# Causal attention rounds with two score banks and four side banks of PSUM in place of three and three

### What is the reference?

```python
qg = q.reshape(b, t, G, HKV, K)
scores = jnp.einsum('btghk,bThk->bghtT', qg, k)
mask = jnp.tril(jnp.ones((t, t), bool))
scores = jnp.where(mask, scores, -jnp.inf) / np.float32(np.sqrt(K))
p = jax.nn.softmax(scores, axis=-1)
out = jnp.einsum('bghtT,bThv->btghv', p, v).reshape(b, t, HQ * V)
return out @ wo
```

### What does the change do?

One of the two `psO` banks is given from the scores to the side work. There are two score banks in turn and four side banks in turn. The waits and the padding follow from the two constants. No instruction is added, removed or moved to another engine.

```diff
-SCORES = 3
+SCORES = 2
 assert SPR % RING == 0 and SPR % SCORES == 0 and RING > LAG
...
-SB = 3
+SB = 4
...
-        score_banks = [psS[:, 0, 0:512], psS[:, 0, 512:1024], psO[:, 0, :]]
+        score_banks = [psS[:, 0, 0:512], psS[:, 0, 512:1024]]
         out_banks = [psS[:, 1, 0:512], psS[:, 1, 512:1024]]
-        side_banks = [psT[:, 0, :], psT[:, 1, :], psO[:, 1, :]]
+        side_banks = [psT[:, 0, :], psT[:, 1, :], psO[:, 0, :], psO[:, 1, :]]
```

### What did one profiled run look like?

How to read it: one execution, slowest core, us unless ns; L and a number is a source line. 1 busy time by engine, 2 the same in 40 slices (tenths; PEclk the granted TensorE clock), 3 DMA queues, 4 the chain that set the end, 5 groups by cost and what they waited for, 6 DMA issues and landing times.

```text
span 1309.5 us, 36076 instructions
## 1 busy us (share of the span) xinstructions
PE 1118.2 (85%) x14984; PEld 839.0 (64%) x14984; DVE 1048.1 (80%) x2168; ACT 870.7 (66%) x1508; POOL 1000.8 (76%) x795
## 2 busy tenths in 40 slices
PE   4979886899999999999999999999999997500981
PEld 2777783466776767767677776776767776500881
DVE  6587765889898898989989889888898875692665
ACT  3656572598888888888889888888888894100330
POOL 3555875599898988989899898898888996236454
PEclk8889997899999999999999999999999998555995
DMA  6250002221221311213112131121211200031793
GB/s 221 47 146 2 2 18 85 70 77 39 69 59 45 77 38 53 63 57 78 38 53 62 42 93 38 54 62 50 69 38 27 62 3 2 0 114 60 221 299 143
DMA packets 49246, 90.84 MB, mean 69 GB/s; under 512 B 8896, under 2 KB 19136, under 8 KB 48832
## 3 DMA queue, kind: packets, MB, share of 16 engines
q1 hardware_dynamic: 46128, 81.21, 21.7%
q0 software_dynamic: 2960, 7.38, 2.2%
HBM read 43.96 MB, written 13.01 MB: 44 GB/s over the span
## 4 chain that ended last, share of the span: by engine, by line
PE 61%; DVE 20%; POOL 7%; issue 4%; SPq 3%; ACT 3%; DMA 2%; POOLq 0%; DVEq 0%; ACTq 0%
PE psT L1131 6%; PE psS L1206 5%; PE psS L1205 5%; PE psS L1227 5%; PE psS L1228 4%; PE psT L1119 4%; PE psS L1229 4%; PE psT L1154 3%; PE psO L1206 3%; PE psO L1205 3%; PE psO L1131 3%; DVE pmax L1609 3%; POOL rows_in L741 2%; PE psO L1119 2%; DVE psT L1586 2%
## 5 line engine op out<-in xcount | busy, mean ns | idle before, releaser
L713 POOL TENSOR_TENSOR probs<-arena,probs 128x512 f16<-128x512 f32 x576 | 656.5, 1162 | 93.0 <-ACT probs L911 90.2
L911 ACT ACTIVATE probs<-arena 128x512 f16<-128x512 f32 x576 | 361.2, 627 | 14.6
L1227 PE MATMUL psS<-vb,probs 128*128 128x65 f16 x2304 | 302.3, 192 | 3.4 <-POOL probs L713 1.2
L1228 PE MATMUL psS<-vb,probs 128*128 128x64 f16 x2304 | 303.6, 194 | 0.0
L1229 PE MATMUL psS<-vb,probs 128*128 128x65 f16 x2304 | 301.7, 192 | 0.0
L923 ACT ACTIVATE arena<-psS 128x512 f32<-128x512 f32 x384 | 225.9, 588 | 94.3 <-PE psS L1206 54.7
L1227 PEld LDWEIGHTS psS<-vb,probs 128*128 128x128 f16 x2304 | 220.1, 97 | 67.3 <-issue 10.5
L1228 PEld LDWEIGHTS psS<-vb,probs 128*128 128x128 f16 x2304 | 215.4, 97 | 50.9
L1609 DVE TENSOR_REDUCE pmax<-psT 128x1 f32<-128x512 f32 (+1 forms) x341 | 218.8, 645 | 26.3 <-PE psT L1134 13.6
L1229 PEld LDWEIGHTS psS<-vb,probs 128*128 128x128 f16 x2304 | 216.7, 98 | 0.0
L1131 PE MATMUL psT<-arena 128*128 128x512 f16 (+3 forms) x507 | 158.1, 330 | 2.7 <-DVE pmax L1611 2.1
(11 more groups left out here) (278 smaller groups left out, 2889.3 us busy)
## 6 DMA issues: line engine op xcount, KB each, us to landing
arena<-arena SPq DMA_DIRECT2D x240, 128.0 KB, 2.4
arena<-w_exp_dram SPq DMA_DIRECT2D x40, 384.0 KB, 4.2
arena<-xnT_d SPq DMA_DIRECT2D x16, 512.0 KB, 3.7
wkv<-w_d SPq DMA_DIRECT2D x16, 352.0 KB, 4.2
rows_in<-arena POOLq DMA_DIRECT2D x1, 2580.0 KB, 20.3
arena<-rows_in SPq DMA_DIRECT2D x40, 64.5 KB, 3.4
arena<-x_dram SPq DMA_DIRECT2D x4, 512.0 KB, 5.2
hres<-x_dram SPq DMA_DIRECT2D x4, 512.0 KB, 4.9
```

What stands on the lines that cost most here:

```text
L713: pool.tensor_tensor(pl[:, r, :], pf[:, r, :], ph[:, r, :], ALU.subtract).then_inc(lo_P, 1)
L911: act.activation(ph[:, s % RING, :], pf[:, s % RING, :], ACT.Copy).then_inc(b_hi, 1)
L1227: pe.matmul(dst, high, vb[:, p, j, 0:OW], start=first, stop=False, skip_group_check=True)
L1228: pe.matmul(dst[:, 0:HD], high, vb[:, p, j, HD + 2:VW], start=False, stop=False, skip_group_check=True)
```

### How fast was the old version?

| | us |
|---|---|
| median of 3 runs | 1313.04 |
| lowest and highest of them | 1310.7 and 1314.91 |
| the profiled execution | 1311.32 |
| its span, first to last instruction | 1309.5 |
| the 16 rounds in it, from 240.3 to 1096.7 | 856.4 |

### Faster or slower?

Faster: a run takes 0.88% less time than it did.

The changed kernel takes 0.9912 of the time of the kernel before, with a 95% interval of 0.9886 to 0.9939: medians of 1301.48 against 1311.27 us over six runs each, 8 to 15 us less. Beside the experiments it was measured again: 0.9908, interval 0.9890 to 0.9926. The forecast was 9.6 us less, 1303.4 us.

A forecast was written before the change was run, and what follows sets the result against it. PE was taken to pace the rounds, losing time waiting for DVE's reads of side banks. Terms 4.8 + 2.1 + 1.5 + 2.0 - 0.8 = 9.6 us, so 1313.0 - 9.6 = 1303.4 us; range 1296.5 to 1312.

The forecast's parts named there:

- Front of rounds 1 to 14: Up to slot 5, PE's k and q fills stop waiting for k reads; 0.34 us a round, 4.8 us saved.
- The take-back in slot 5: Before the first values matmul, PE waits for the normalisation, keeping only 0.34 of 0.51 us; sign: waits of 0.1 to 0.2.
- The r fill of slot 6: In rounds 0, 1, 2, 6 and 7 it stops waiting for a late max read; 2.1 us saved in sum.
- Max fills and the rest: Max fill waits in rounds with a late norm step go; 1.5 of 2.1 us kept as saving.
- Round 0: First round, its front bank waits alone: DVE idle gaps go and the q fill comes earlier; 2.0 us saved.
- What stays at the start of rounds: First max fill still waits for the previous round's last max read, eight of nine waits; nothing counted.
- The score bank: Scores wait for the exp two slots before, in round 0 (0.43) and round 6 (0.38); 0.8 us lost.
- forecast case: Whole kernel at 1300 to 1307 us, likeliest 1303.4; chance 0.56.
- 1: Every side wait in the rounds goes, as the normalisation doesn't hold slot 5; 1297.3 us, chance 0.14.
- 2: DVE sets the pace of the rounds, so only round 0's 2.0 us remains; 1311 us, chance 0.20.
- 3: Two score banks hold PE up at the exp two slots before; slower, 1314 us, chance 0.08.
- 4: A whole round runs at 1.2 GHz and costs its 54 us once more; about 1357 us, chance 0.02.

The follow-up runs named there:

- e2: Changed kernel with the first normalisation of each head moved on DVE from slot 3 to slot 2; 0.9859 of the time of the kernel before.
- e3: Changed kernel without padding entries, side banks numbered on from round to round; 0.9871 of the time of the kernel before.
- e4: Changed kernel without padding and with the first normalisation of each head in slot 2; 0.9831 of the time of the kernel before.
- second trace: Trace of the unaltered changed kernel, measured again beside the experiments; rounds 0 to 15 take 842.3 us against 853.1 in the kernel before.
- first trace: Trace of the changed kernel from its first measurement; rounds 0 to 15 take 841.6 us against 853.1 in the kernel before.
- e8: Kernel before (three score, three side banks) without padding entries, side banks numbered on from round to round; 0.9985 of its time.
- e1: Kernel before with two score banks in place of three, still three side banks, one bank idle; 0.9987 of its time.
- e9: Kernel before (three score, three side banks) without padding and with the first normalisation of each head in slot 2; 0.9950 of its time.

### Why was the prediction right, step by step?

- *What bounds the rounds.* PE, with DVE second: right. The rounds got shorter by taking waits of PE away, and again by taking the next ones away (e2, e3, e4).
- *Front of rounds 1 to 14.* Right in mechanism, the term too small: 0.34 us a round was predicted, 0.43 to 0.45 measured in the eight rounds without other waits removed (4, 5, 9 to 14; round 10: 53.55 to 53.10). What was mis-sized is the step "its reads and the normalisation among them (L1648) don't move". They do by 0.07 us: counted from the first scores of the round (782.44, in the first row below, and 770.83), the normalisation ended at 790.58 - 782.44 = 8.14 us before and at 778.90 - 770.83 = 8.07 now. DVE's second k read (L1584) had waited a little for its fill, in a gap too short to be marked in the timeline: it started 0.39 us after the max read in front of it (L1611) before, and 0.33 now. With the 0.34 that is 0.41 at slot 5; the last 0.03 stay open. 14 x 0.1 = 1.4 us is the whole difference between the 8.0 us that the terms make for rounds 1 to 15 (4.8 + 2.1 + 1.5 less round 6's 0.38) and the 9.4 measured.

```profile
782.44 0.10 PEld L1205 LDWEIGHTS psS<-arena 128*128 128x128 f16 x1
...
786.84 0.41 DVE L1611 TENSOR_REDUCE pmax<-psT 128x2 f32<-128x256 f32 x1
787.23 0.68 DVE L1584 TENSOR_TENSOR arena<-psT,trig 64x512 f32<-64x512 f32 x1
```

```profile
775.23 0.41 DVE L1611 TENSOR_REDUCE pmax<-psO 128x2 f32<-128x256 f32 x1
775.56 0.67 DVE L1584 TENSOR_TENSOR arena<-psT,trig 64x512 f32<-64x512 f32 x1
```

- *The take-back in slot 5.* Right, place and cost: PE stands there for as long as the row of slot 23 had said, 0.12 us after the normalisation, and e2 gives 0.17 us back (0.51 - 0.34). Only the sign to look for was put too small: the waits were to read 0.1 to 0.2 us and read 0.31, since idle time of weight loads isn't the cost (last section).
- *The r fill of slot 6.* Right: round 1 is 1.00 us shorter, 0.56 beyond the front's 0.44 (0.55 predicted). The q fill behind it waits for the r read, as the prediction had it. Rounds 2 and 7 are 0.68 and 0.64 beyond it: 0.5 at this r fill, and 0.15 at the r fill of slot 15, which had no marked wait before.
- *Max fills and the rest.* Round 8 is 0.27 beyond the front, round 3 0.61. Together rounds 1, 2, 3, 6, 7 and 8 are 3.3 us beyond it, and 3.4 without round 6's 0.18 us of score wait; 2.1 + 1.5 = 3.6 were predicted. Right.
- *Round 0.* 2.0 less the score wait of 0.43 were predicted, 1.6. At a like clock 1.35 was measured (0.98 before, 0.97 in the second trace), and there the score waits cost nothing. So the term was too large by about 0.6. Max fills now wait for the two k reads there (1.6 and 1.1 us in the two traces), which the prediction didn't have; how much of the 0.6 that makes isn't shown. The 2.02 of the first trace are the clock's in part.
- *What stays at the start of rounds.* Right: eight waits, and e3 and e8 show that the padding makes them.
- *The score bank.* 0.8 us predicted, 0.2 measured (e1): round 6 paid 0.18, half of its 0.38, and round 0 paid nothing of its 0.43, since PE meets a wait for POOL there that takes the delay up (two of the three waits for an exp are in round 0, as named, one in round 6). The prediction's lower bound, "From below it could cost 0", was nearer.
- *The prologue.* It was put at nothing, without a word, and gained 0.8 to 0.9 us.
- *The sum.* Rounds and prologue gained 12.4 and 11.6 us in the two traces, so 9.6 was too small by two to three, and the errors of the terms partly cancel. That the medians differ by 9.8 us in the first measurement, so near to 9.6, is partly luck; in the second they differ by 12.1.
- *The chances.* The forecast case held. Of the rivals, 1 fails at the wait in slot 5, which is there; 2 and 3 are refuted by e2 and e1. 4, the clock, didn't occur as written: the granted clock is 1.00 in rounds 1 to 15 in every trace. But the prediction's reading that the trace shows no swing of the clock in the rounds leaves out the start of round 0, which is at the lower level for 1.9 us in the trace of before.

### What carries over to other kernels?

Price a buffer at both ends before moving it: look for the reader that holds the next writer in each ring, and count how often the writer would come too early with one buffer fewer. Here a ring with a spare buffer (median of 1.5 us to spare) gave one up for 0.2 us, and a ring one short earned 11. And look at what comes next after a wait goes (here a normalisation with 0.46 us to spare), and at the seams of a ring: padding to a multiple of its size took the depth away at the start of eight of the sixteen rounds, with three buffers as with four. Look also at the clock of a stretch before its length is put down to an edit: with round 0 in the sum the score bank reads four times too dear.

### What did the runs show that I had not expected?

A wait of PE shows as idle time of its weight loads, and that isn't what it costs. The first wait of round 12 reads 0.76 us idle, and 0.43 us came back when it was removed (e3), since the scores in front of it still ran, until 877.69 + 0.38 = 878.07 by the row below; the waits of round 10's k and q fills read 0.25 and 0.26, and 0.61 us a round came back when nothing else held PE (e9 against e4).

```profile
877.69 0.38 PE L1206 MATMUL psS<-arena 65*128 65x512 f16 x1
```

The stages outside the rounds scatter more than a change of this size. The first scores start between 237.7 and 240.6 us in the eleven traces with three or four side banks, of which the prologue's bank waits make 0.9 us (with two side banks they start at 243.8). From the end of the last scores to the end of the span it takes 211 to 219 us in the twelve traces, with the same code there but for the banks, while regular rounds repeat within 0.03 us. What makes this scatter wasn't looked into, and neither was what sets how long the clock stays at its lower level at the start of round 0. The scatter is why the rounds' lengths, and not whole runs, decide the experiments here.
